# Expert pairs packed in one table word, and the down projection moved to the head of a slot's iteration

### What is the reference?

```python
def ffn(x, gate_w, biases, w1, w3, w2, sw1, sw3, sw2):
    xt = x.reshape(Bb * Ss, D)
    shared = jax.nn.silu(xt @ sw1) * (xt @ sw3) @ sw2
    scores = xt @ gate_w.T
    _, idx = jax.lax.top_k(scores + biases, K)
    topv, _ = jax.lax.top_k(scores, K)
    p = jax.nn.sigmoid(topv)
    p = p / jnp.sum(p, axis=-1, keepdims=True)
    h = jax.nn.silu(jnp.einsum('td,edh->eth', xt, w1)) * jnp.einsum('td,edh->eth', xt, w3)
    y = jnp.einsum('eth,ehd->etd', h, w2)
    onehot = jax.nn.one_hot(idx, E, dtype=xt.dtype)
    comb = jnp.einsum('tk,tke->te', p, onehot)
    return (jnp.einsum('te,etd->td', comb, y) + shared).reshape(Bb, Ss, D)
```

### Which lines change?

The table holds one word for a slot in place of two, with the second expert shifted up by eleven bits, so one row less is made and turned. At every fourth slot PE loads six words in place of ten, and takes both experts out of each with a mask and a shift. An iteration's order on PE becomes the down projections of slot `it - 3`, the transposes of slot `it` and the up projections of slot `it - 1`, with the loads of registers ahead of the down projections; the six words serve the down projections of slots `it - 3` to `it` and the up projections of slots `it - 1` to `it + 2`. PE's loop runs one iteration longer. The columns' names in the other engines' code change only in form.

```diff
@@ -56,6 +56,7 @@
 TABLE = -(-(SLOTS + LEAD) // 4) * 4 + 4
 ENTRIES = 2 * NP + 1
 NOWHERE = 1 << 20
+SHIFT = 11
 
 
 def positive(n):
...
@@ -195,13 +196,13 @@
...
-        slot_w = part_of_spare(2 * TABLE)[0:1].bitcast(I32).rearrange("p (t x) -> p t x", x=2)
+        slot_w = part_of_spare(TABLE)[0:1].bitcast(I32)
...
@@ -299,9 +300,9 @@
                 if isinstance(t, int) and not 0 <= t < SLOTS:
                     return None
                 return t, (n - lag) % RING, turn + (n - lag) // RING
-            return [slot(lag) for lag in range(3)]
-
-        def slot_steps(eng, step):
+            return [slot(lag) for lag in range(4)]
+
+        def slot_steps(eng, step, lags=2):
 
 
             for it in range(RING):
@@ -314,7 +315,7 @@
             with eng.Fori(MID_TURN + 1, TURNS) as i:
                 for n in range(RING):
                     step(i * RING + n, i, n)
-            for it in range(TURNS * RING, SLOTS + 2):
+            for it in range(TURNS * RING, SLOTS + lags):
                 step(it, it // RING, it % RING)
 
         def table_entries(engine, table, at, count, most):
...
@@ -694,7 +695,7 @@
                     nc.vector.memset(ones_w, 1.0).then_inc(table_step, 1)
                     nc.vector.memset(tiles_end[:, 0:1], 0.0).then_inc(table_step, 1)
                     nc.vector.memset(first_row[:, 0:1], 0.0).then_inc(table_step, 1)
-                    nc.vector.tensor_copy(change[:, 1:4, :], change_s).then_inc(table_step, 1)
+                    nc.vector.tensor_copy(change[:, 1:3, :], change_s).then_inc(table_step, 1)
                 dve.wait_ge(count_psum, g + 1)
                 step_no = 4 + 10 * g
                 n = (g + 1) * NP
@@ -730,7 +731,7 @@
                 dve.wait_ge(table_step, step_no + 7)
                 nc.vector.tensor_tensor(change[:, 0, 0:m], first_row[:, 1:m + 1], first_row[:, 0:m], ALU.subtract).then_inc(table_step, 1)
                 dve.wait_ge(table_step, step_no + 8)
-                nc.vector.tensor_tensor(weighed[:, :, 0:m], change[:, :, 0:m], reached[:, 0:m].unsqueeze(1).to_broadcast([P, 4, m]), ALU.mult).then_inc(table_step, 1)
+                nc.vector.tensor_tensor(weighed[:, :, 0:m], change[:, :, 0:m], reached[:, 0:m].unsqueeze(1).to_broadcast([P, 3, m]), ALU.mult).then_inc(table_step, 1)
                 dve.wait_ge(table_step, step_no + 9)
                 nc.vector.tensor_reduce(found, weighed[:, :, 0:m], AX.X, ALU.add).then_inc(table_step, 1)
                 dve.wait_ge(table_step, step_no + 10)
@@ -744,7 +745,7 @@
                 count = to.stop - to.start
                 bank = P_S if g else P_QR
                 nc.vector.tensor_copy(slot_row[:, to], bank[0:1, 0:count])
-                nc.vector.tensor_copy(slot_w[:, to, :], bank[0:1, P:3 * P].rearrange("p (x t) -> p t x", x=2)[:, 0:count, :]).then_inc(table_ready, 1)
+                nc.vector.tensor_copy(slot_w[:, to], bank[0:1, P:P + count]).then_inc(table_ready, 1)
 
             def step(it, pair, u):
                 s1, s2, s3, s4, s5 = stages(it, pair, u)
...
@@ -1022,7 +1023,7 @@
 
                 pe.wait_ge(found_ready, g + 1)
                 bank = P_S if g else P_QR
-                for k, n in enumerate((0, 2, 3)):
+                for k, n in enumerate((0, 2)):
                     last = nc.tensor.transpose(bank[0:1, k * P:(k + 1) * P], found[:, n:n + 1], ident_s)
                 last.then_inc(found_psum, 1)
 
@@ -1244,7 +1245,7 @@
             expert = []
 
             def slot_step(it, turn, n):
-                s1, s2, s3 = slots(it, turn, n)
+                s1, s2, _, s4 = slots(it, turn, n)
 
                 if isinstance(it, int) and it == 1:
                     pe.wait_ge(y_added, 2 * B)
@@ -1252,9 +1253,19 @@
                     pe.wait_ge(table_ready, 2)
 
                 if n % 4 == 0:
-                    expert[:] = table_entries(mybir.EngineType.PE, slot_w[:].rearrange("p t x -> p (t x)"), 2 * it + 4, 10, (E - 1) * HC * C)
-
-
+                    packed = table_entries(mybir.EngineType.PE, slot_w, it + 1, 6, (E - 1) * HC * C * ((1 << SHIFT) + 1))
+                    expert[:] = [(w & (E - 1) * HC * C, (w >> SHIFT) & (E - 1) * HC * C) for w in packed]
+
+
+                if s4:
+                    t, v, used = s4
+                    pe.wait_ge(hid_e_ready, t + 1)
+                    for x in range(2):
+                        for hc in range(HC):
+                            cols = bass.ds(expert[n % 4][x] + hc * C, C)
+                            last = nc.tensor.matmul(P_Y[v % 2][:, x * C:(x + 1) * C], hid_e[v % 2][:, (x * HC + hc) * R:(x * HC + hc + 1) * R],
+                                                    w2_s[:, cols], start=(hc == 0), stop=(hc == HC - 1))
+                    last.then_inc(ye_psum, 1)
                 if s1:
                     t, v, used = s1
                     pe.wait_ge(xg_loaded[v], 16 * used + 16)
@@ -1267,29 +1278,16 @@
                     pe.wait_ge(xg_t_ready, t + 1)
                     if isinstance(it, int) and it == 2:
                         pe.wait_ge(fill_row_ready, 1)
-                    if not s3 and positive(t - 1):
-                        pe.wait_ge(hid_e_ready, t - 1)
                     pe.sem_inc(passed_pe, 1)
                     for bank, made, w in ((P_E1, e1_psum, 0), (P_E3, e3_psum, HID)):
                         for x in range(2):
                             for hc in range(HC):
-                                cols = bass.ds(expert[2 * (n % 4 + 1) + x] * 2 + (w + hc * C), C)
+                                cols = bass.ds(expert[n % 4 + 2][x] * 2 + (w + hc * C), C)
                                 last = split_product(bank[v % 2][:, (x * HC + hc) * R:(x * HC + hc + 1) * R], w13_h[:, cols], w13_l[:, cols], xg_t[v % 2])
                         last.then_inc(made, 1)
                 if isinstance(it, int) and it == 1:
                     turn_found(1)
-                if s3:
-                    t, v, used = s3
-                    pe.wait_ge(hid_e_ready, t + 1)
-                    if not s2 and positive(t - 1):
-                        pe.wait_ge(ye_saved, t - 1)
-                    for x in range(2):
-                        for hc in range(HC):
-                            cols = bass.ds(expert[2 * (n % 4) + x] + hc * C, C)
-                            last = nc.tensor.matmul(P_Y[v % 2][:, x * C:(x + 1) * C], hid_e[v % 2][:, (x * HC + hc) * R:(x * HC + hc + 1) * R],
-                                                    w2_s[:, cols], start=(hc == 0), stop=(hc == HC - 1))
-                    last.then_inc(ye_psum, 1)
-            slot_steps(pe, slot_step)
+            slot_steps(pe, slot_step, 3)
 
 
 def constants():
@@ -1317,7 +1315,7 @@
     entry = np.concatenate([c, c])
     step = np.append(-R * sign[entry], 0)
     start = np.append(np.where(forward, home, home - R)[entry], FILL_AT)
-    facts = np.array([np.append(R * sign[entry], 0), np.append(pairs[entry, 0] * (HC * C), 0), np.append(pairs[entry, 1] * (HC * C), HC * C)])
+    facts = np.array([np.append(R * sign[entry], 0), np.append((pairs[entry, 0] + (pairs[entry, 1] << SHIFT)) * (HC * C), 0)])
     changes = np.diff(facts, axis=1, prepend=0)
     slot = np.arange(P)[:, None] + np.array([[0, LATER]]) - LEAD
     fill = np.where(forward, home, home - R)
```

More of the change, by code:

```diff
@@ L183, in audio_tower @@
         hid_e = [part_of_spare(2 * HC * C) for n in range(2)]
-        tables_s = part_of_spare(2 + 5 * ENTRIES + 2 * NP)
+        tables_s = part_of_spare(2 + 4 * ENTRIES + 2 * NP)
         slot_no_s = tables_s[:, 0:2]
         step_s, home_s = (tables_s[:, 2 + n * ENTRIES:2 + (n + 1) * ENTRIES] for n in range(2))
-        change_s = tables_s[:, 2 + 2 * ENTRIES:2 + 5 * ENTRIES].rearrange("p (n e) -> p n e", n=3)
-        fill_sign_s, fill_base_s = (tables_s[:, 2 + 5 * ENTRIES + n * NP:2 + 5 * ENTRIES + (n + 1) * NP] for n in range(2))
+        change_s = tables_s[:, 2 + 2 * ENTRIES:2 + 4 * ENTRIES].rearrange("p (n e) -> p n e", n=2)
+        fill_sign_s, fill_base_s = (tables_s[:, 2 + 4 * ENTRIES + n * NP:2 + 4 * ENTRIES + (n + 1) * NP] for n in range(2))
         counts = part_of_spare(NP)
@@ L197, in audio_tower @@
         first_row = part_of_spare(1 + ENTRIES)
-        change = part_of_spare(4 * ENTRIES).rearrange("p (n e) -> p n e", n=4)
+        change = part_of_spare(3 * ENTRIES).rearrange("p (n e) -> p n e", n=3)
         reached = part_of_spare(ENTRIES)
-        weighed = part_of_spare(4 * ENTRIES).rearrange("p (n e) -> p n e", n=4)
-        found = part_of_spare(4)
+        weighed = part_of_spare(3 * ENTRIES).rearrange("p (n e) -> p n e", n=3)
+        found = part_of_spare(3)
         ones_w = part_of_spare(2 * NP)
         slot_row = part_of_spare(TABLE)[0:1].bitcast(I32)
-        slot_w = part_of_spare(2 * TABLE)[0:1].bitcast(I32).rearrange("p (t x) -> p t x", x=2)
+        slot_w = part_of_spare(TABLE)[0:1].bitcast(I32)
         fill_f = part_of_spare(NP)[0:1]
@@ L609, in slot_step @@
             def slot_step(it, turn, n):
```

(4 more changed lines are left out.)

### What did one profiled run look like?

How to read it: one execution, slowest core, us unless ns; L and a number is a source line. 1 busy time by engine, 2 the same in 40 slices (tenths; PEclk the granted TensorE clock), 3 DMA queues, 4 the chain that set the end, 5 groups by cost and what they waited for, 6 DMA issues and landing times.

```text
span 1029.2 us, 27877 instructions
## 1 busy us (share of the span) xinstructions
PE 874.3 (85%) x8550; PEld 769.8 (75%) x8551; DVE 593.3 (58%) x2339; ACT 431.7 (42%) x751; POOL 346.7 (34%) x382
## 2 busy tenths in 40 slices
PE   4789999999999999886758888888888888888886
PEld 3677788777877888764447788788887887777776
DVE  4368988888888888877523343433444434344343
ACT  1556666656666666643312223222232332222221
POOL 2112444444444444434332322222333222222332
PEclk9799999999999999998789988888888889999888
DMA  6000222222221111111262221122222211112110
GB/s 238 20 21 20 59 58 59 60 57 58 58 58 54 46 49 32 30 34 43 75 195 64 57 59 55 54 59 62 62 59 56 62 53 55 49 53 57 48 42 0
DMA packets 39767, 59.98 MB, mean 58 GB/s; under 512 B 8528, under 2 KB 31316, under 8 KB 39445
## 3 DMA queue, kind: packets, MB, share of 16 engines
q1 hardware_dynamic: 27918, 31.75, 11.3%
q0 software_dynamic: 10784, 23.35, 7.5%
q10 hardware_dynamic: 999, 4.12, 1.0%
HBM read 32.00 MB, written 29.34 MB: 60 GB/s over the span
## 4 chain that ended last, share of the span: by engine, by line
PE 43%; issue 8%; SPq 3%; DVE 2%; ACT 0%; DMA 0%; POOLq 0%; POOL 0%; DVEq 0%; ACTq 0%
PE bank L1289 15%; PE bank L1007 9%; PE bank L1009 8%; PE bank L1008 7%; PE bank L1262 2%; SPq L322 1%; SPq L355 1%; PE bank L1164 1%; PE bank L1140 0%; SPq L378 0%; ACT xn_t L515 0%; PE bank L1129 0%; DMA resid<-routed 0%; PE bank L1104 0%; DVE top_idx L874 0%
## 5 line engine op out<-in xcount | busy, mean ns | idle before, releaser
L446 POOL DMA_INDIRECT out<-resid x145 | 140.7, 970 | 363.1 <-DVE resid L997 354.1
L988 DVE TENSOR_TENSOR resid<-resid,bank 128x512 f32<-128x512 f32 x145 | 99.7, 688 | 253.7 <-PE bank L1009 253.6
L1007 PE MATMUL bank<-resid,w_h 128*128 128x128 f16 x1160 | 241.5, 238 | 0.5 <-ACT resid L617 0.3
L1009 PE MATMUL bank<-resid,w_l 128*128 128x128 f16 x1160 | 241.6, 237 | 0.0
L1008 PE MATMUL bank<-resid,w_h 128*128 128x128 f16 x1160 | 241.0, 237 | 0.0
L413 POOL DMA_INDIRECT routed<-rows,dst x128 | 129.6, 1012 | 220.2 <-issue 219.6
L617 ACT COPY resid<-bank 128x256 f16<-128x256 f16 x145 | 53.9, 372 | 303.3 <-PE bank L1262 303.2
L1289 PE MATMUL bank<-w_s,resid 128*128 x1160 | 177.5, 300 | 0.0
L1289 PEld LDWEIGHTS bank<-w_s,resid 128*128 128x128 f32 x1160 | 155.8, 209 | 2.7 <-issue 0.2
L1007 PEld LDWEIGHTS bank<-resid,w_h 128*128 x1160 | 121.8, 105 | 16.8 <-issue 5.2
L1009 PEld LDWEIGHTS bank<-resid,w_l 128*128 x1160 | 124.2, 107 | 0.4
(11 more groups left out here) (156 smaller groups left out, 1680.0 us busy)
## 6 DMA issues: line engine op xcount, KB each, us to landing
resid<-routed SPq DMA_DIRECT2D x145, 130.0 KB, 2.1
x_in<-x_t SPq DMA_DIRECT2D x16, 480.5 KB, 4.3
routed<-filler SPq DMA_DIRECT2D x29, 130.0 KB
out<-resid POOLq DMA_INDIRECT x145, 2.3
resid<-w ACTq DMA_DIRECT2D x1, 2048.0 KB, 8.5
routed<-rows,dst POOLq DMA_INDIRECT x128
w_s<-w ACTq DMA_DIRECT2D x1, 1024.0 KB, 10.6
q_dec<-exp_bits SPq DMA_DIRECT2D x1, 397.0 KB, 5.1
```

Of the source, the lines that this page charges most:

```text
L446: nc.gpsimd.indirect_dma_start(out.rearrange("b f d -> (b f) d"), bass.IndirectOffsetOnAxis(xg[v][:, C:C + 1].bitcast(I32), 0), y_s[v], No ...
L988: nc.vector.tensor_tensor(hid_e[v % 2], gate_e[v % 2], P_E3[v % 2][:], ALU.mult).then_inc(hid_e_ready, 1)
L1007: nc.tensor.matmul(to, w_high, x[:, 0, :], start=True, stop=False)
L1009: return nc.tensor.matmul(to, w_low, x[:, 0, :], start=False, stop=True)
```

### What were the times without the change?

| | us |
|---|---|
| median of 3 runs | 1029.28 (1026.64 to 1030.82) |
| the profiled execution, its own time | 1031.02 |
| its span in the trace | 1029.2 |
| TensorE matmuls (PE), busy | 874.3 (85%) |
| VectorE (DVE), busy | 593.3 (58%) |
| ScalarE (ACT), busy | 431.7 (42%) |
| GpSimd (POOL), busy | 346.7 (34%) |
| mean granted clock of TensorE | 0.924 of full |

### What happened to the run time?

Run time went up by 0.67%.

The kernel with the change took 1036.26 us (median of four runs, 1034.7 to 1037.21) against 1029.77 us before on the same chip: ratio 1.0067, 95% interval [1.0041, 1.0092]. It became slower by 6.5 us, where 49 us less had been forecast. The span of its profiled execution is 1032.9 us, its mean granted clock 0.965 (0.924 before).

What follows compares the result with a forecast made beforehand. The prediction took TensorE to set the expert stage's pace: 30 us less from shorter gaps, minus 5 us for register work, plus 24 us from the half clock, sum 49 us less, giving 980 us, range 938 to 1022.

Steps and rivals of the forecast that it cites:

- the array's matmuls set the pace: Expert stage: TensorE sets the pace, so its idle gaps and half-clock slots were counted as time on the path.
- the new register work: Masks and shifts unpacking the words on PE: 5 us taken back, also for a load hiding less behind up projections.
- 24 us back from the half clock: Behind PE's gaps, shortened to about 1.4 us: clock stays up after some four in ten, 0.36 x 67 = 24 us less.
- the gap gave 2 us more than forecast: PE's 36 load gaps in the expert stage: four words fewer each, 4 x 0.21 x 36 = 30 us less.
- a slot of 2.40 us: Expert stage: slot after a half-clock slot of 4.27 us; difference 1.87 us per four slots, about 67 us over 36 groups.
- A word costs 0.22 us of gap: PE's register loads at every fourth slot: 2.08 us for ten words, estimated at 0.21 us a word.
- the load hide less behind the short up projections: Gap now follows up projections, matmuls 0.06 us apart, hiding little of a load; part of the 5 us taken back.
- The rival that came true: Unpacking reissued at a slot's twelve weight addresses, sequencer behind matmuls: 0.3 us a slot, about 1043 us; slower given 0.10.

### Why was the prediction wrong?

**The cause.** In the expert stage the pace is set by how fast PE's sequencer issues instructions, not by the array. The change took 0.87 us out of each of the 36 gaps in which PE stands idle at every fourth slot while words are loaded into its registers (2.08 us with ten words, 1.21 us with six), about 32 us, and put 38 more register operations, the masks and shifts that unpack the words, into each eight slots, which made every slot 0.27 us longer: 0.27 x 145 = 39 us. The difference is the 7 us by which it is slower. With the mask behind the shift left out, which changes no value, 24 of the 38 operations go, and the kernel took 1001.79 us, 29 us less than the kernel before in the same runs (1031.03), with the gap and the clock of the change. Fetching a longer loop is not what costs here: between 632 and 740 us no DMA queue moved an instruction packet in the trace before or after, and eight slots took 27.4 to 27.6 and 27.8 us there, as elsewhere.

**The step that failed: that the array's matmuls set the pace.** Two terms of the forecast rest on it, and both missed: 5 us for the new register work, which measured 39, and 24 us back from the half clock, of which next to nothing came. That is 34 and 24 us of the 56 between 980 and 1036 us; the gap gave 2 us more than forecast. The forecast read a slot of 2.40 us behind a slot at half clock as the time that a slot takes. It was the array working off instructions issued while it ran slowly. Four slots of the same kernel that stayed at full clock took 13.84 us with their gap, four that began with a slot at half clock 13.97 us (13.85 and 13.94 us in the mean of four and of eight such groups). With 16 of the 24 up matmuls of each slot cut to half their columns, the kernel before took 1028.89 us against 1030.3 us: that much array time was free.

**Clock and issue.** Four slots took the same time, within 0.13 us, with and without a slot at half clock at their head (granted clock 0.50 from 702 to 704 us): the issue of instructions did not slow down with the array. That agrees with the Trainium skill, "TensorE: Matmul & The Clock Gate", section "Wait — 56ns, not 53.3ns?", by which PE's sequencer runs at 1.2 GHz whatever the array does. The two or three slots of 2.40 us behind a stretch at half clock show that a good part of a slot can be issued ahead. The Trainium skill, on the same page under "Architectural detail: the array is 16× 32×32, not 1× 128×128", gives TensorE's queue a depth of 64, which no run here measured.

**The register work was mis-sized.** The forecast took 5 us back for masks and shifts, part of it for a load that hides less; they cost 39. Masks alone, put on the ten words of the kernel before, cost 31 us for 20 operations in eight slots. The price of one is 0.056 us between the two traces, 0.08 us where 24 were taken away from the change, and 0.09 us in the old order, both where 20 masks were added and where the packing alone brought 31 operations; why it is lower in the new order stays open.

**The half clock that was to be given back.** The forecast had the clock stay up after four gaps in ten, for 24 us. Over 96 slots of the stage it stayed up after 22 of 24 gaps, against 4 of 24 in the kernel before (mean granted clock 0.99 for 0.90), and that gave next to nothing: in the kernel before, a group with a slot at half clock was about 0.1 us longer than one without, not 1.87, since the issue of instructions did not become faster.

**What held.** A word costs 0.22 us of gap (two words more in the kernel before: 2.53 for 2.08 us), 0.27 us of time; the forecast had 0.21. The Trainium skill, "Runtime: NRT & Kernel Launch", gives about 200 ns a register for `TENSOR_LOAD` in "Instruction fetch mechanics", and its "Terms" say that this loads from HBM; here the words come from SBUF, and the number is close. The forecast also had the load hide less behind the short up projections: twelve words left 3.16 us of gap behind them, with the down projections moved to the head of the iteration, and 2.53 behind the down projections in the old order. That fits, but the first work behind the gap changed too, so the reason is not shown. With the words packed, old and new order took nearly the same, 1037.93 and 1036.26 us.

**The rival that came true.** The forecast's strongest way to the other side was that the unpacking makes the sequencer fall behind the matmuls, 0.3 us a slot, for 1043 us, and it was given one chance in ten. Its size was right (0.27 us); its reason was only partly so: the compiled loop does not unpack at each of a slot's twelve weight addresses but once for each word, which makes under five operations more in a slot (38 in eight). A mask is an operation of its own, while the shift, once no mask follows, goes into the instruction that already computes the address.

### What carries over to other kernels?

Where a loop takes its addresses from registers, look at the spacing of matmuls in a slot with nothing issued ahead of it (0.24 us for three here, where the array needs 0.167): if that is wider than the array's time and no wait stands there, the sequencer is likely the bound, and then, as here, neither fewer columns nor a higher clock will help. A load of a register was worth two to four operations here (0.22 against 0.06 to 0.09 us), so packing words pays only if unpacking them takes fewer; count the operations in the compiled loop before changing it. The fastest slots of a trace need not be typical ones: look at what ran just ahead of them.

### What did the runs show of the hardware that was not expected?

A stretch of TensorE at half clock can be nearly free: a first slot of 4.27 us, most of it at half clock, in place of 3.21 us made four slots 0.13 us longer, because issuing went on. What the half clock costs where gaps are longer is not shown: with the new order and twelve words to load, the clock was 0.84 over 96 slots and the gaps 3.16 us, and eight slots without their gaps took 23.76 us against 23.23 in the kernel before.

Of two gaps that follow one another in the kernel before, the one of 1.86 us at 918 us was followed by a slot at full clock (matmuls of 0.22 us, three in 0.24 us), the one of 2.34 us at 931 us by matmuls of 0.31 us. The length of the gap alone does not decide it: one of 1.83 us, ending at 700.76 us, was followed by matmuls of 0.31 us as well. After the change's gaps (1.21 us in the mean) such matmuls came only twice in the 24 groups of four slots of the 96.
